# All phases from gated attention on in one block, with semaphore waits in place of barriers

## What was changed

The seven seams between the eight phases lose their barriers: one `nc.Block()` is opened after the setup and held to the end. A phase hands on `core.arriving` (the semaphores of the weights that it prepared) and `core.leaving` (what later code must wait for). SyncE and TensorE wait for the arriving weights, and each engine waits for those parts of the phase before whose buffers or banks it reuses. Semaphores are cleared on GpSimd one phase later (`retire`). The memory gate reads its first block straight from x and the split context, and no longer from GpSimd's copies. The dummies at the end of gated attention and self-attention are deleted, and four of cross-attention write bank 0 instead of bank 7.

```diff
+JOINED = ((0, 1), (1, 2), (2, 3), (3, 4), (4, 5), (5, 6), (6, 7))

-    def end_phase(self):
-
-        self.nc.clear_and_free_semaphores(self.phase_sems)
-        self.nc.all_engine_barrier()
+    def end_phase(self, joined=False):
+
+        self.kept_sems.append(self.phase_sems)
         self.phase_sems, self.front_sems = self.front_sems, []
+        self.joined = joined
+        if not joined:
+            self.group.close()
+            self.old_sems, self.kept_sems = sum(self.kept_sems, []), []
+
+    def retire(self):
+
+        if len(self.kept_sems) > 1:
+            self.nc.clear_and_free_semaphores(self.kept_sems.pop(0))
+
+    def block(self):
+
+        if not self.joined:
+            if self.old_sems:
+                self.nc.clear_and_free_semaphores(self.old_sems)
+            self.opened = self.group.enter_context(self.nc.Block())
+        return nullcontext(self.opened)

+class Leaving:
+
+    def __init__(self, **done):
+        self.done = done
+
+    def wait(self, eng, *names):
+
+        for name in names:
+            sem, count = self.done[name]
+            eng.wait_ge(sem, count)

 # every phase
-    with nc.Block() as block:
+    with core.block() as block:
...
 # gated_attention
             def head():
+                if n:
+                    sp.wait_ge(arriving.low_done, NB)
                 following.load(sp, 0)
...
         def _(pool):
+            core.retire()
...
             def head():
+                if n:
+                    pe.wait_ge(arriving.low_done, NB)
                 project_keys(0, 0)
                 project_keys(0, 1)
+                if n:
+                    leaving.wait(pe, "expert_sums")
                 keep_clock(pe, core, 7, 3)
...
                 finish_block(NB - 1)
-                keep_clock(pe, core, 1, 5)
...
-    core.front = front
+    core.front, core.arriving = front, following
+    core.leaving = Leaving(
+        rows_out=(ring_o.full_of("wo"), ring_o.filled("wo", NB - 1)),
+        row_sums=(ring_o.empty_of("wo"), NB + 1),
+        value_banks=(ring1.empty_of("v11"), ring1.drained("v11", NB - 1)),
+        value_bank_1=(ring1.empty_of("v10"), ring1.drained("v10", NB - 1)),
+        value_bank_0=(ring1.empty_of("v01"), ring1.drained("v01", NB - 1)))
 # feed_forward
             def head():
+                sp.wait_ge(arriving.low_done, NB)
                 following.load(sp, 0)
...
                 norm.invert(pool, 1)
+                leaving.wait(pool, "rows_out")
                 following.split(pool, 0, started)
...
                     pe_wait_free(pe, ring, job, t)
+                    if first(t) and i == 1:
+                        leaving.wait(pe, "row_sums")
...
             def head():
+                pe.wait_ge(arriving.low_done, NB)
+                leaving.wait(pe, "value_bank_0", "value_bank_1", "value_banks")
                 up(0)
 # memory_gate
         def _(pool):
+            core.retire()
+            leaving.wait(pool, "rows_out")
             pool.memset(prob[:, :, :, :], 0.0).then_inc(zeroed, 1)
...
             def head():
-                bring_rows(0)
-                bring_context(0)
-                bring_rows(1)
-                bring_context(1)
+                bring_rows(1, False)
+                bring_context(1, False)
                 following.split(pool, 0, zeroed)
...
             def turn_rows(t):
-                pe.wait_ge(rows_ready, t + 1)
+                if not first(t):
+                    pe.wait_ge(rows_ready, t)
                 pe_wait_free(pe, ring1, "xt", t)
+                block = core.x if first(t) else rows
...
             def head():
-                pe.wait_ge(zeroed, 1)
+                pe.wait_ge(arriving.low_done, NB)
                 turn_rows(0)
                 memory_turned(0)
                 memory(0)
                 score(0)
                 turn_rows(1)
+                pe.wait_ge(zeroed, 1)
 # self_attention
             def head():
+                core.retire()
+                leaving.wait(pool, "rows_done")
                 pool.memset(vals[:, :, :, :, :], 0.0).then_inc(cleared, 1)
...
             def head():
+                pe.wait_ge(arriving.low_done, NB)
                 for k in range(BT):
                     project_qk(0, k)
+                leaving.wait(pe, "context_sums")
                 sum_types()
...
                     project_out(NB - 1, k)
-                keep_clock(pe, core, 3, 5)
 # cross_attention
             def head():
+                core.retire()
+                leaving.wait(pool, "rows_out")
                 bring_context(0)
...
             def head():
+                pe.wait_ge(arriving.low_done, NB)
                 project_keys(0)
-                keep_clock(pe, core, 7, 4)
+                keep_clock(pe, core, 0, 4)
                 project_queries(0)
                 score(0, 0)
                 score(0, 1)
                 project_values(0, 0)
+                leaving.wait(pe, "row_sums_0", "row_sums")
                 keep_clock(pe, core, 7, 6)
 # experts
                 sp.dma_start(core.x[:, a:b, :], rows_in[:, a:b, :]).then_inc(done, 16)
+            sp.wait_ge(arriving.low_done, NB)
             following.load(sp, 0)
...
             turned.transpose(pe, 0)
+            pe.wait_ge(arriving.low_done, NB)
             keep_clock(pe, core, 7, 4)
...
 # build_program
         for n in phases:
             steps[n]()
             if n != phases[-1]:
-                core.end_phase()
+                core.end_phase((n, n + 1) in JOINED)
+        core.group.close()
```

More of the change, by code:

```diff
@@ L17 @@
-from contextlib import ExitStack
+from contextlib import ExitStack, nullcontext
 import numpy as np
@@ L183, in __init__ @@
         self.spare = sb("spare", [P, 3])
-        self.phase_sems, self.front_sems = [], []
+        self.phase_sems, self.front_sems, self.kept_sems, self.old_sems = [], [], [], []
+        self.joined, self.opened, self.group = False, None, ExitStack()
+        self.arriving, self.leaving = None, None
         self.ahead, self.front = False, None
@@ L775, in gated_attention @@
     following = NextWeights(core, n + 1)
+    arriving, leaving = core.arriving, core.leaving
     front = Front(core, lambda: rows_of_feed_forward(core, n + 1, xn, y, xh, xl))
@@ L1298, in _ @@
             sweep(dve, head, step, lambda: residual(NB - 1))
+    core.arriving = following
+    core.leaving = Leaving(rows_out=(ring.full_of("w2"), ring.filled("w2", NB - 1)))
 def memory_gate(core, n):
@@ L1338, in _, with bring_rows, bring_context @@
         def _(pool):
+            core.retire()
+            leaving.wait(pool, "rows_out")
             pool.memset(prob[:, :, :, :], 0.0).then_inc(zeroed, 1)
-            def bring_rows(t):
-                if not first(t):
+            def bring_rows(t, reused=True):
+                if reused:
                     pool.wait_ge(ring1.full_of("xt"), ring1.filled("xt", t - 1))
                 pool.tensor_copy(rows[:, :, :], core.x[:, block_tiles(t), :]).then_inc(rows_ready, 1)
-            def bring_context(t):
-                if not first(t):
+            def bring_context(t, reused=True):
+                if reused:
                     pool.wait_ge(ring1.full_of("mp"), ring1.filled("mp", t - 1))
@@ L1378, in turn_rows @@
                         done = pe.transpose(psum[:, ring1.bank("xt"), (c * BT + k) * P:(c * BT + k + 1) * P],
-                                            rows[:, k, c * P:(c + 1) * P], core.col("ident"))
+                                            block[:, k, c * P:(c + 1) * P], core.col("ident"))
                 done.then_inc(ring1.full_of("xt"), 1)
@@ L1389, in memory @@
             def memory(t):
-                pe.wait_ge(copied, 2 * t + 2)
+                if not first(t):
+                    pe.wait_ge(copied, 2 * t)
                 pe_wait_free(pe, ring1, "mp", t)
+                parts = (core.ctx_h, core.ctx_l) if first(t) else (ch_b, cl_b)
                 for k in range(BT):
-                    done = three(pe, psum[:, ring1.bank("mp"), k * D:(k + 1) * D], [b[:, tile(k)] for b in (ch_b, cl_b)], wm, True, True)
+                    done = three(pe, psum[:, ring1.bank("mp"), k * D:(k + 1) * D], [b[:, tile(k)] for b in parts], wm, True, True)
                 done.then_inc(ring1.full_of("mp"), 1)
@@ L1604, in _ @@
             tail()
-    core.front = front
+    core.front, core.arriving = front, following
+    core.leaving = Leaving(
+        rows_done=(fused_done, 3 * NB),
+        context_sums=(ring2.empty_of("cx"), ring2.drained("cx", NB - 1)))
 def add_experts(dve, core, ring, jobs, mixed, t):
@@ L2010, in _ @@
             sweep(dve, head, step, tail)
-    core.front = front
+    core.front, core.arriving = front, following
+    core.leaving = Leaving(
+        rows_out=(ring2.full_of("d1"), ring2.filled("d1", NB - 1)),
+        row_sums_0=(ring2.empty_of("d0"), ring2.drained("d0", NB - 1)),
+        row_sums=(ring2.empty_of("d1"), ring2.drained("d1", NB - 1)))
```

(3 more changed lines are left out.)

## The program it belongs to

```python
def reference(x, ctx, ...):
    x = gated_attention(x, ctx, mask)        # layernorm, 16 heads, softmax, tanh gate
    x = x + tanh(ff_gate) * gelu(layernorm(x) @ W1) @ W2
    x = rmsnorm(x + sigmoid([x, c] @ W_gate + b) * c)   # c: softmax(x @ mem.T / 16) @ mem, mem = ctx @ W_mem
    x = x + where(vm, self_att(...) @ v_dense, self_att(...) @ l_dense)   # causal, rotary, two sets of weights
    x = x + cross_att(rmsnorm(x), ctx) @ cdense
    m = rmsnorm(x)
    x = x + where(vm, (silu(m @ v_gate) * (m @ v_up)) @ v_down,
                      (silu(m @ l_gate) * (m @ l_up)) @ l_down)
    x = gated_attention(x, ctx, mask)
    x = x + tanh(ff_gate) * gelu(layernorm(x) @ W1) @ W2
    return x
```

## The kernel as it stood

| | before |
|---|---|
| time, median of 3 runs | 1176.33 us (1173.69 to 1177.61) |
| profiled execution | 1173.12 us, span 1171.3 us |
| PE busy | 1077.7 us (92%) |
| PEld busy | 952.6 us (81%) |
| DVE busy | 726.3 us (62%) |
| ACT busy | 544.3 us (46%) |
| POOL busy | 421.0 us (36%) |
| mean granted clock of TensorE | 0.981 |
| HBM traffic | 30 GB/s over the span |

### Profiler output for the unedited kernel

The page is one execution under the profiler, slowest core; times in us unless marked ns, Lnnn a source line. Parts: engine busy times, 40 slices in busy tenths (PEclk is TensorE's granted clock), DMA queues, the critical chain, the costliest instruction groups (busy, mean ns, idle before and its releaser), DMA issues. The chain is left out here.

```text
span 1171.3 us, 33041 instructions
## 1 busy us (share of the span) xinstructions
PE 1077.7 (92%) x12735; PEld 952.6 (81%) x12735; DVE 726.3 (62%) x1434; ACT 544.3 (46%) x1073; POOL 421.0 (36%) x601
## 2 busy tenths in 40 slices
PE   4999999999989879999978885999979999999998
PEld 3899999799978757777645553999968999998998
DVE  4655544566638867888947773666526544555675
ACT  3665556432234335646446773333226556653221
POOL 3633433111125425243335775233135454331000
PEclk9999999999989989999989998999989999999999
DMA  7212311120000000000001113211112322221000
GB/s 242 48 45 58 76 45 45 37 88 6 6 28 27 18 4 3 3 2 3 1 19 47 55 56 102 71 51 46 33 46 70 84 58 58 54 49 33 27 18 27
DMA packets 56705, 52.40 MB, mean 45 GB/s; under 512 B 4552, under 2 KB 49168, under 8 KB 56528
## 3 DMA queue, kind: packets, MB, share of 16 engines
q1 hardware_dynamic: 54784, 47.21, 15.0%
q0 software_dynamic: 1632, 4.46, 1.2%
q10 hardware_dynamic: 240, 0.06, 0.0%
HBM read 26.28 MB, written 8.65 MB: 30 GB/s over the span
## 5 line engine op out<-in xcount | busy, mean ns | idle before, releaser
L526 POOL TENSOR_TENSOR p_e<-p_e,p_inverse 128x1024 f32<-128x1024 f32 x48 | 91.4, 1905 | 208.5 <-DVE p_inverse L522 208.5
L506 DVE TENSOR_REDUCE p_top<-psum 128x16 f32<-128x1024 f32 x64 | 78.2, 1222 | 139.1 <-PE psum L934 125.8
L465 PE MATMUL psum<-p_xh,w_h 128*128 128x256 f32 x512 | 146.0, 285 | 4.5 <-PEq L221 2.3
L466 PE MATMUL psum<-p_xl,w_h 128*128 128x256 f32 x512 | 144.9, 283 | 0.0
L467 PE MATMUL psum<-p_xh,w_l 128*128 128x256 f32 x512 | 144.9, 283 | 0.0
L583 ACT ACTIVATE p_pt<-psum 128x512 f32<-128x512 f32 x128 | 69.5, 594 | 77.3 <-PE psum L574 77.3
L465 PE MATMUL psum<-w_h,p_hid_h 128*128 128x256 f32 (+1 forms) x358 | 103.4, 289 | 0.3 <-DVE x L2523 0.3
L465 PEld LDWEIGHTS psum<-p_xh,w_h 128*128 128x128 f32 x512 | 97.6, 191 | 6.8 <-issue 3.5
L467 PE MATMUL psum<-w_h,p_hid_l 128*128 128x256 f32 (+1 forms) x358 | 100.8, 282 | 0.0
L466 PE MATMUL psum<-w_l,p_hid_h 128*128 128x256 f32 (+1 forms) x358 | 100.7, 281 | 0.0
L465 PE MATMUL psum<-w_h,p_oh 128*128 128x256 f32 (+1 forms) x304 | 95.5, 314 | 2.6 <-POOL p_ol L563 2.6
(11 more groups left out here) (267 smaller groups left out, 3051.8 us busy)
## 6 DMA issues: line engine op xcount, KB each, us to landing
p_vals<-p_staged SPq DMA_DIRECT2D x64, 256.0 KB, 4.5
w_raw<-in_w SPq DMA_DIRECT2D x24, 256.0 KB, 3.8
w_raw<-in_w SPq DMA_DIRECT2D x8, 536.0 KB, 3.9
w_raw<-in_w SPq DMA_DIRECT2D x8, 384.0 KB, 3.4
sorted_in<-x SPq DMA_DIRECT2D x17, 128.0 KB, 1.9
sorted_out<-x SPq DMA_DIRECT2D x17, 128.0 KB, 1.7
raw_w<-in_w SPq DMA_DIRECT2D x4, 512.0 KB, 7.0
out<-x SPq DMA_DIRECT2D x8, 256.0 KB, 2.1
```

The source lines that it names most:

```text
L465: pe.matmul(out, sh, mh, start=start, stop=False)
L466: pe.matmul(out, sh, ml, start=False, stop=False)
L506: dve.tensor_reduce(self.top[:, k, :], self.scores(k), AX.X, ALU.max).then_inc(self.top_done, 1)
L526: pool.tensor_tensor(self.e[:, k], self.e[:, k], wide(self.inverse[:, k, :], 2, SEQ), ALU.mult)\
```

## On the chip

Change in run time: -1.4%.

| | before | after |
|---|---|---|
| time, median of 6 runs each | 1176.12 us (1173.69 to 1178.73) | 1159.58 us (1157.31 to 1160.03) |
| ratio | | 0.9855, 95% interval 0.9839 to 0.987 |
| span of the profiled execution | 1171.3 us | 1157.9 us |
| PE busy | 1077.7 us (92%) | 1071.9 us (93%) |
| POOL busy | 421.0 us | 419.3 us |

The account below looks back on a forecast made before the run. TensorE, busy 92% of the span, was taken as the bound. Terms 9.4 - 0.4 + 2.8 + 0.5 + 0.7 = 13.0 us took 1176.3 to 1163.3 us, range 1158 to 1169 us.

Parts of the forecast that it names:

- the two seams into a feed-forward: Seams into the first and last feed-forward: deleted dummies plus the barrier wait cost 2.4 us in all at such a seam.
- what becomes of the dummies: At three seams five dummy matmuls of 1.25 us precede the barrier; deleting them was counted as 3 x 1.25 us gained.
- into self-attention, 2.0 us forecast: Seam from memory gate to self-attention: the start at 415.80 becomes 413.8 at best, so 2.9 of 4.91 us stay.
- VectorE finishes the split rows only at 413.74: Into self-attention: TensorE must wait for VectorE's split rows, so it starts at 413.8 at best instead of 415.80.
- into the experts, 0.7 us forecast: Seam from cross-attention: SyncE loads sorted rows near 724.1 instead of 725.8, 1.7 us gained, 1.0 us given back.
- the 1.0 us given back for a low clock after the longer pause: Into the experts: ten dummies run far ahead of the first transposes, so low-clock matmuls after the pause lose 1.0 us.
- the memory gate, 3.3 us forecast: Seam into the memory gate: first rows straight from x save the 2.8 us wait and perhaps 0.5 us of slow matmuls.
- the 0.5 us for slow matmuls behind the pause: Into the memory gate: with the wait gone, perhaps 0.5 us of slow matmuls after the pause go too.
- cross-attention, 2.3 us forecast: Seam into cross-attention: barrier wait and dummies go, less 0.4 us because the keys must wait for VectorE's last residual.
- the 0.4 us taken off: Into cross-attention: 0.4 us subtracted from the gain, since the keys must wait for VectorE's last residual.
- back from the experts, nothing forecast: Seam behind the experts: the first block hangs on GpSimd's gather of stored rows, so the barrier's 2.0 us are worth nothing.
- The strongest way to the other side: Engines running ahead idle TensorE; the clock falls at six seams, 2.5 us lost each, about 1178 us; slower had chance 0.02.

## Looking back

### Why the prediction was right in direction and range, and too small

The prediction was 13 us less, 1163.3 us with a range of 1158 to 1169 us; measured were 16.5 us less, 1159.58 us (ratio 0.9855, 0.9839 to 0.987).

**The main cause is the seven barriers: without them TensorE no longer waits at each seam for the slowest engine and the meeting, and starts the next phase as soon as its own data are there.** With all barriers put back and the rest of the change kept, the kernel took 1173.57 us beside 1174.26 us for the kernel before (ratio 0.9991, 0.9974 to 1.0009), so the rest of the change alone is worth 3.1 us at most. With the barriers gone, the dummies kept and the rest as changed it took 1163.36 us, 10.9 us less; the last 3.7 us come only when the dummies go together with the barriers. From the two profiles of each kernel, the stretches around the seams (from a late ScalarE instruction of one phase to an early one of the next) add up to 200.2 us before and 182.6 us after, 17.6 us less; the rest of the span is 1.2 us longer (973.4 to 974.7 us), and the spans differ by 16.4 us, as the medians do by 16.5.

The seams gained 4.6 us more than the forecast 13.0, and the rest of the span took 1.2 us of it back. So the range held in part by luck: the misses have one sign, and the time lies 1.6 us above its lower end.

**Right: the two seams into a feed-forward.** The prediction had 2.4 us for each, the five dummies and the wait on the barrier behind them, and measured are 2.4 and 2.5 us. TensorE now starts the projections 0.36 us behind the start of the last group of gated attention, while VectorE's residual runs beside them. It needed only to be seen that the first two banks and the split rows are ready well before.

**Right: what becomes of the dummies.** They filled a wait. Behind a barrier they cost next to nothing (from the last matmul of gated attention to the first projection 2.50 us with them, 2.22 and 2.51 us without, at the two seams), and without it they stand in the way: put back into the changed kernel they made it 1163.36 us, against 1159.71 us for a kernel without them run beside it, and three seams 0.9 to 1.1 us longer each. With the barriers but without the dummies, the first feed-forward ran 3 us at the low clock behind a pause of 1.94 us, and that seam grew by 1.2 us; at the last seam a pause of 2.23 us cost nothing. One profile of that kernel does not show whether the missing dummies or chance brought the low clock.

**Too small: into self-attention, 2.0 us forecast, 3.1 measured.** The step that failed is "VectorE finishes the split rows only at 413.74". That is the end of a row of the timeline that merges four instructions. The first projection needed less: after the change it started 0.99 us behind the start of these four and 0.6 us before their end, and 3.69 us behind it before, so 2.7 us came back and not 2.0. The other 0.4 us are clock: the projections run slow behind the pause (0.63 us, granted clock 0.50) before they reach 0.39 us, 10 and 12 of them in the two profiles before and 7 and 10 after. That a shorter pause ends with fewer slow matmuls is likely and not shown: behind pauses of 4.9 to 5.3 us four profiles have 10, 12, 8 and 11 of them, behind pauses of 2.2 us four have 7, 10, 7 and 7. With this one barrier put back, the stretch from the low parts to the first count of the types, a matmul behind all of these projections, took 12.0 us, against 8.2 and 8.7 us without.

**Too small: into the experts, 0.7 us forecast, 2.2 measured.** The first half held exactly: from the issue of the last scatter of rows to the issue of the load that brings them back sorted 4.14 us before (725.79 - 721.65) and 2.42 us after (715.20 - 712.78), 1.7 us as forecast. The barrier had waited there for nothing that the load needs. What failed is the 1.0 us given back for a low clock after the longer pause. From the first transposes to the first Silu the kernel before took 4.8 and 6.4 us in two executions, the changed one 5.9 and 5.3 us: no loss on average. With the ten dummies held until the scatter had landed, the pause fell from 8.7 to 2.1 us and the stretch still took 6.4 us. The one profile that the prediction had was an execution in which the clock happened to be up. The last 0.5 us are the flight of the load itself: its first part lands 3.2 to 3.4 us behind its issue in the three profiles with a barrier ahead of it and 2.7 to 2.8 us in the five without, and VectorE starts 0.02 us later in each; why the load takes longer right behind the barrier, I did not test.

**Too small: the memory gate, 3.3 us forecast, 3.9 measured,** with 1 to 1.4 us from execution to execution in either kernel. The first transposes start 0.12 us behind the start of the feed-forward's last matmul instead of 3.09, 3.0 us for the 2.8 of the wait; the term that was mis-sized is the 0.5 us for slow matmuls behind the pause, where the profiles show 0.9 us less from the first transposes to the second exponential. Reading x in place takes GpSimd's copy out of the chain, and with the barriers on this edit alone makes the seam 2.1 to 3.5 us shorter (20.0 against 22.1 and 23.5 us): TensorE starts 1.0 us earlier, and behind a pause of 1.84 instead of 2.80 us the matmuls run at 0.28 instead of 0.40 us, in the one profile of that kernel. It is the one part of the change that gains without the join; at the first seam the low clock took 1.2 us of it back in that profile.

**Nearly right: cross-attention, 2.3 us forecast, 2.6 measured.** VectorE does copy the keys out of their bank only behind its last residual, and TensorE's queries wait for that (0.64 us against 0.17): they start 2.38 us behind the keys, 2.00 before, the 0.4 us taken off.

**Nearly right: back from the experts, nothing forecast, 0.8 us measured.** The first rows hang on the stored tile and the gather, as foreseen: from the end of VectorE's last addition to the gather's issue 2.30 us before and 2.01 after. TensorE's 2 us of head start turned into a longer pause, 7.5 us instead of 3.9 and 5.5, and it paid no clock for that: the nine dummies behind it took 4.05 us before and 3.9 and 3.6 us after, the first queries after them 0.78 and 0.68 us before and 0.52 and 0.47 us after. From the first transposes behind the pause to the first exponential it is 18.3 and 17.8 us before, 17.7 and 17.4 us after; that, more than the gather, is the 0.8 us.

**The strongest way to the other side did not come.** The pauses before the experts and behind them did grow, to 8.7 and 7.5 us, and the first matmuls behind them are slow, as they were in all but one of the same places in the two profiles before; each of these seams is still shorter. The 1.2 us by which the rest of the span grew on average are no more than its spread from one execution of a kernel to the next (1.6 and 2.3 us). One step of it stays open: the second of cross-attention took 7.9 us in both profiles of the kernel before and 9.1 to 9.5 us in all six with the change, barriers on or off.

On the clock, the profiles show the same code behind the same pause at either of the two levels: in the kernel before the experts' transposes took 0.66 us in one execution and 1.12 in another, behind pauses of 2.38 and 2.20 us. The Trainium skill, "TensorE: Matmul & The Clock Gate", Part 1, under "What's actually happening", says that the chip judges activity in windows that run freely and do not start with the kernel, so that the same kernel shows different numbers of slow matmuls from run to run; the traces agree that the number differs from run to run, by up to 1.4 us a seam.

### What to carry to other kernels

Price a barrier by the engine that bounds the kernel, from its last useful instruction to its first one behind the seam, and count dummies that stand in that gap as part of it. Then ask which data the first instruction behind the seam needs: here five seams gained 2.4 to 3.9 us, one bound by a DMA round trip 2.2 us because the next transfer could be issued at once, and one 0.8 us because the data were late anyway. When barriers go, take the clock-keeping matmuls next to them away as well; and do not book gains or losses of the clock at a single pause from one profile.

### What the runs showed of the hardware

- A meeting of all engines cost 1.0 to 1.2 us behind the last engine's last instruction in the kernel before (1.1 us from 232.56 to 233.63, 1.0 us from 328.94 to 329.95), and 1.0 to 1.4 us in the kernel with the barriers put back. Where GpSimd's last work was an indirect DMA, it took 3.2 us behind that instruction (722.61 to 725.79); without the barrier SyncE issued the load that needs the scattered rows 1.5 us behind it (713.74 to 715.20).
- In the second block of the first gated attention TensorE paused 0.7 to 1.3 us between two identical matmuls in every profile looked at but one, with "issue" as the reason, in both kernels; the profile without it is the first of the kernel before. Its stretch from the second to the third exponential took 13.8 us, against 14.8 to 15.4 in the seven others; this 1.1 us and the 1.6 us of the second step of cross-attention are most of the 3.1 us by which the first two spans differ less than the medians:

```profile
55.29 1.03 PE L953 MATMUL psum<-p_pt,p_vals 64*64 64x64 f32 x53
57.43 0.45 PE L953 MATMUL psum<-p_pt,p_vals 64*64 64x64 f32 x11 [1.10 <-issue]
```

That is the kernel before in its second profile; in its first, all 64 of these matmuls stand in one row without a pause (55.05, 1.16 us).
